# Seven constant fills issued from ScalarE's DMA queue at the end of its visit, not from SyncE's between its loads

## Chip, cores and metric

One Trainium2 chip, one core. The metric is the device time of one execution in microseconds. The median of three executions of the kernel before is 1958.09 us (1955.14 to 1965.4).

## What is computed

Two blocks of a metaformer over x, (16, 128, 32, 32) in float32: 16 images, 128 channels, 1024 positions. The work around the change is in the first block's mixer; the slots that are filled belong to its expert layer.

```python
x = x + _L0_conv_ref(_ln_c(x), ...)      # mixer of block 1
t = _to_tokens(x)
t = t + _L0_ffn_ref(_ln_t(t), ...)       # 8 experts, top 2 of each token
x = _from_tokens(t, x)
x = x + _L1_conv_ref(_ln_c(x), ...)      # 7x7 depthwise convolution
t = t + _L1_ffn_ref(_ln_t(t), ...)       # 8 experts, capacity 2560
...
# in the mixer, for each image:
y = sigmoid(relu(x.mean((2, 3)) @ se_w1.T + se_b1) @ se_w2.T + se_b2)
out32 = x * y                            # gate per channel
gus_out = einsum('pyx,bcyx->bpc', gus, out32)
logits = einsum('bcyx,bcyxk->byxk', sig, sigp) / c     # 3x3 neighbours
out_csa = einsum('byxk,bcyxk->byxc', softmax(logits), ffp)
z = einsum('oi,biyx->boyx', down_w, concat([gus_out, out_csa]))
# then a norm of z per image and channel and a leaky ReLU
```

## The kernel before, and the names that matter

The program is written by hand for each engine, with semaphores between them; the order on each engine and each DMA queue is the order of the code. SP (SyncE) and ACT (ScalarE) each have a hardware DMA queue of their own; POOL (GpSimd) has a software queue for indirect DMAs.

**The first stage** is a software pipeline over eight pairs of images. Every engine has a function `visit(i, s, front, mid, back)`, which `pipeline` calls for i = 0 to 8. Visit i does the front of pair i (transpose, norm, gate, attention over 3x3 neighbours), the middle of pair i-1 (the product z, `product(j)` for its eight slices j) and the back of pair i-2 (norm of z, residual, transpose to tokens, routing logits). After visits 4 and 7 (`ROUTED`) a group of tokens is routed to experts: DVE works out slots, and ACT two weights (`weights(r)`).

**SP in a visit** issues: the prefetch of the next pair of x into `xc` (L445, after PE has read the old one); the residual images `xr` (L451); two edge copies (L456, L457), after `xs_ready`; then sixteen loads of 64 KB each, eight for each image, that lay out the attention's result again, `g2r` from `g2n` (L461). DVE frees them two by two (`g2_ready`, after L1604). At the end of visits 1 to 7 comes the fill, `fill_slots` (L433).

**Who needs `g2r`.** PE's `product(0)` of visit i+1 runs sixteen matmuls (L807), waits until all sixteen loads of visit i have landed (`g2r_in`), and closes the slice with two matmuls at L811. Its other seven slices, and the transposes of the next pair (L824), come behind this wait in PE's order.

**The fills.** `slots[m]` is a table in HBM, one row of 134 words (536 bytes) for each place of an expert tile of token group m. Its rows get a constant (`fill`, one row in each SBUF partition) before POOL scatters token rows into them (`send`, L683), so that places without a token are marked. A fill DMA writes `rows` rows from each of 128 partitions. Groups 0 and 1 are filled by the seven fills of the pipeline, by the table `FILLS`: 40, 36 and 28 rows for group 0 at visits 1 to 3, 26 rows each for group 1 at visits 4 to 7. POOL waits for `fill_out0` and `fill_out1` before its first send to each group. Group 2 is filled later in small pieces beside the experts (`FILLS_BESIDE`), which the change leaves as they are.

**ACT in a visit** copies PSUM banks, applies the activations, and ends with `z_out(7)` (L1195). In visits 2 to 5 it then issues eight writes of convolution taps to HBM (`taps`, L1269, 112 KB each). After visits 4 and 7 `weights(r)` follows (L1277). Its first work of the next visit is `z_norm` (L1171), which waits for DVE's scale (L1486).

**POOL** keeps at most eight sends in flight (`SENDS_AHEAD`): a send waits until the one eight before it has landed.

Of the kernel before, what the change touches and what calls it, by code (L numbers as in the profile page):

```python
# [12 lines left out]
P = 128  # L13
# [108 lines left out]
G_PAIRS = tuple(-(-(2 * n + E8 - 1) // (2 * PT)) * PT for n in G_BLOCKS)  # L122
# [21 lines left out]
ROW_W = P + 6  # L144
# [31 lines left out]
def metaformer(nc, x, se_w1, se_b1, se_w2, se_b2, down_w, gus, moe_wg, moe_w1, moe_w2, moe_w3, moe_b3,  # L176
               codebook, conv_bias, gate_w, ffn_w1, ffn_b1, ffn_w2, ffn_b2, out):
    hid = se_w1.shape[0]
    with ExitStack() as ctx:
        sems = {}  # L180

        def sem(name):
            if name not in sems:
                sems[name] = ctx.enter_context(nc.semaphore(name))
            return sems[name]
# [38 lines left out]
        fill = arena.take(ROW_W)  # L224
# [113 lines left out]
        def scratch(name, *shape):  # L338
            return nc.dram_tensor(name, shape, F32, kind="Internal").ap()

        slots = [scratch(f"slots_{g}", G_PAIRS[g] * PAIR, ROW_W) for g in range(GROUPS)]
# [42 lines left out]
        def other_weights(T):  # L384
            return w13_other[MIXED_PAIRS.index(T) % 3]

        inverse, next_place = gp[1][:, 0:E8 * CT], zp[0][:, 0:E8 * CT]
        UNUSED = 2 * TOKENS + 1
        HOTS = [(blk, k) for blk in range(NBLK) for k in range(2)]
# [16 lines left out]
        def _(sp):  # L406
# [24 lines left out]
            def fill_slots(m, first, rows):  # L431

                sp.dma_start(slots[m].rearrange("(p r) w -> p r w", p=P)[:, bass.ds(first, rows), :],  # L433
                             fill.rearrange("p (a w) -> p a w", a=1).to_broadcast([P, rows, ROW_W])
                             ).then_inc(sem(f"fill_out{m}"), 16)

            part = G_PAIRS[1] // 2
            FILLS = {1: (0, 0, 40), 2: (0, 40, 36), 3: (0, 76, 2 * G_PAIRS[0] - 76),
                     **{i: (1, part * (i - 4), part) for i in range(4, 8)}}

            def visit(i, s, front, mid, back):
                if front and not (isinstance(i, int) and i == PAIRS - 1):

                    sp.wait_ge(sem("f1_done"), 2 * i + 2)
                    sp.dma_start(xc, x[bass.ds(2 * i + 2, 2)].rearrange("b c p -> c b p")).then_inc(sem("x_in"), 16)  # L445
                if mid:

                    for b in range(2):
                        if back:
                            sp.wait_ge(sem("x1_ready"), 2 * (i - 2) + b + 1)  # L450
                        sp.dma_start(xr[b], x[bass.ds(2 * (i - 1) + b, 1)].rearrange("b c p -> c (b p)")  # L451
                                     ).then_inc(sem(f"res_in{b}"), 16)
                if front:
                    sp.wait_ge(sem("xs_ready"), i + 1)
                    to, src = (z.rearrange("p b k c -> p (b k) c")[:, :, 0:P] for z in (edge_x, xs[s]))
                    sp.dma_start(to[0:IMG, 0:2 * KB - 1], src[0:IMG, 1:2 * KB]).then_inc(sem("expert_in0"), 16)  # L456
                    sp.dma_start(to[P - IMG:P, 1:2 * KB], src[P - IMG:P, 0:2 * KB - 1]).then_inc(sem("expert_in0"), 16)  # L457
                    for b in range(2):
                        for k in range(KB):
                            sp.wait_ge(sem("g2_ready"), 4 * (2 * i + b) + k // 2 + 1)  # L460
                            sp.dma_start(g2r[s][16 * k:16 * k + 16, b].rearrange("a j c -> a j c"), g2n[:, k, :]  # L461
                                         ).then_inc(sem("g2r_in"), 16)
                if i in FILLS:
                    if i == 1:
                        sp.wait_ge(sem("pool_const"), 1)
                    fill_slots(*FILLS[i])

            pipeline(sp, visit, aside=aside)


# [113 lines left out]
            for turn in range(NBLK // TURN4):  # L584
                sp.wait_ge(sem("norm4_ready"), turn + 1)
                part = slice(TURN4 * turn, TURN4 * turn + TURN4)
# [579 lines left out]
        def _(act):  # L1166
# [22 lines left out]
            def visit(i, s, front, mid, back):  # L1189
# [74 lines left out]
                if 2 <= i < 6:  # L1264

                    act.wait_ge(sem("taps_made"), 1)
                    for n in range(IMG // 4):
                        col = IMG // 4 * (i - 2) + n
                        act.dma_start(taps[bass.ds(col, 1)].rearrange("i c y x -> (i c) y x"),  # L1269
                                      tap_line[:, :, bass.ds(IMG - 1 - col, IMG)]).then_inc(sem("taps_out"), 16)  # L1270

            def weights(r):

                act.wait_ge(sem("gap"), r + 1)
                first, blocks = (G_FIRST + (0, GB))[r], (G_BLOCKS + (GB, GB))[r]
                part = slice(first, first + blocks)
                A(weight[:, 0, part], top[:, 2, 0:blocks], ACT.Sigmoid)  # L1277
                A(weight[:, 1, part], top[:, 2, 0:blocks], ACT.Sigmoid, scale=-1.0).then_inc(sem("weighed"), 1)
# [32 lines left out]
            def last_images(b):  # L1311
# [5 lines left out]
                if b:  # L1317
                    act.wait_ge(sem("lg_done"), PAIRS)
                    A(logits[:, NBLK - 2 * KB:NBLK, :], zp[0][:, 0:2 * KB * E8].rearrange("p (k e) -> p k e", e=E8), ACT.Copy
                      ).then_inc(sem("lg_raw"), 1)  # L1320

            pipeline(act, visit, weights)
            for T, g, n in PAIR_LIST:
                if T in LAST_TURN:
                    last_images(LAST_TURN.index(T))
                hidden_out(T, T % 2)
                if T < NP - 1:
                    tok_t_out(T + 1, 1 - T % 2)
                if T < NP - 2:
                    tok_n_out(T + 2)  # L1330
                if T in LAST_SCALE:
                    z_norm(PAIRS + 1, 1, LAST_SCALE.index(T))
                if T == LAST_RANKS:
                    weights(2)
                if T in NORM_AT:
                    c, blk, end = NORM_AT[T]
                    normalise(c + 1, blk, blk + 2, end)
# [44 lines left out]
            for turn in range(EARLY):  # L1382
                router(turn)
            weights(GROUPS)
            for turn in range(EARLY, NBLK // KB // 2):
                router(turn, turn == NBLK // KB // 2 - 1)
# [689 lines left out]
```

## Time and profile of the kernel before

| | |
|---|---|
| median of three executions | 1958.09 us |
| the profiled execution | 1961.98 us |
| its span, first to last instruction | 1960.2 us |
| PE busy | 1639.0 us (84%) |
| DVE, POOL, ACT busy | 1128.2, 877.7, 780.3 us |
| mean granted TensorE clock | 0.938 |
| SP's queue (q1) | 193452 packets, 195.11 MB |
| ACT's queue (q10) | 33792 packets, 12.06 MB |

All further rows come from this one profiled execution; times in them are microseconds from the start of its span. PE is the matrix engine's matmuls, SPq and ACTq are the DMA issues of SP and ACT, which are not counted as busy time. "Idle before" is the time an engine stood still ahead of an instruction, with what ended it. A DMA issue's duration is that of the issue on its engine, not that of the transfer.

### The profile page before, as it was taken

Reading aid. Unit: us, or ns where it says so; the run is one execution under the profiler, and the core shown is the slowest. Engines: PE = TensorE matmul, PEld = TensorE weight load, DVE = VectorE, ACT = ScalarE, POOL = GpSimd, SP = SyncE. Lnnn points to the kernel's source line nnn. Section 1 sums busy time; section 2 is a strip of 40 time slices with the busy share of each in tenths; the row PEclk is TensorE's granted clock in tenths of the full one; section 3 lists DMA queues with packets and bytes.
Section 4 is the critical chain, followed back from the end, with each engine's and each line's share of the span. In section 5 each row is a group of like instructions: output and inputs, shape, how many; then the busy total and the mean of one; then the engine's idle time right before and its main releaser. Section 6 shows DMA issues by size and latency. Waiting matters only on the chain.

```text
span 1960.2 us, 34868 instructions
## 1 busy us (share of the span) xinstructions
PE 1639.0 (84%) x10117; PEld 1423.8 (73%) x10117; DVE 1128.2 (58%) x4190; ACT 780.3 (40%) x1779; POOL 877.7 (45%) x920
## 2 busy tenths in 40 slices
PE   5898899798999998999999973995788778777734
PEld 5787888687888897889989973994785555555522
DVE  4376678668757644567668756777882111111168
ACT  4323333233254443455545642027684333333312
POOL 3000000765077777777764451000007777777710
PEclk9999999899999999999999996997898999999955
DMA  4275456645767785676766656843002222222168
GB/s 149 62 129 94 103 94 118 125 124 116 159 175 186 192 206 158 199 213 211 213 200 214 210 156 154 173 109 135 1 4 53 67 65 66 64 65 65 54 240 288
DMA packets 255060, 265.10 MB, mean 135 GB/s; under 512 B 68292, under 2 KB 224767, under 8 KB 252204
## 3 DMA queue, kind: packets, MB, share of 16 engines
q1 hardware_dynamic: 193452, 195.11, 39.1%
q0 software_dynamic: 27648, 55.88, 9.6%
q10 hardware_dynamic: 33792, 12.06, 2.3%
q8 instruction: 82, 1.34, 0.3%
q14 instruction: 86, 0.70, 0.1%
HBM read 165.73 MB, written 86.46 MB: 129 GB/s over the span
## 4 chain that ended last, share of the span: by engine, by line
PE 52%; POOL 16%; DVE 11%; issue 9%; DMA 5%; ACT 4%; DVEq 1%; SPq 1%; POOLq 0%; ACTq 0%
PE tp L945 10%; PE zp L807 9%; POOL results L763 6%; POOL arena L749 6%; PE gp L1140 4%; PE gp L980 3%; PE zp L980 3%; PE tp L887 2%; PE zp L945 2%; DMA results<-arena 2%; PE zp L1111 1%; PE gp L903 1%; POOL slots L683 1%; POOL results L715 1%; PE zp L811 1%
## 5 line engine op out<-in xcount | busy, mean ns | idle before, releaser
L683 POOL DMA_INDIRECT slots<-arena x256 | 257.8, 1007 | 464.6 <-DVE arena L1711 323.9
L715 POOL DMA_INDIRECT results<-arena x280 | 280.2, 1001 | 145.8 <-DVE arena L1796 75.4
L945 PE MATMUL tp<-arena 128*128 128x256 f32 x1280 | 320.1, 381 | 7.0 <-DVE arena L1815 5.6
L749 POOL DMA_INDIRECT arena<-table,arena x160 | 153.2, 958 | 215.0 <-DVE arena L1991 166.6
L945 PEld LDWEIGHTS tp<-arena 128*128 128x128 f32 x1280 | 224.3, 191 | 28.4 <-DVE arena L1815 6.3
L807 PE MATMUL zp<-arena 128*128 128x256 f32 x1024 | 235.7, 384 | 10.3 <-ACT arena L1195 10.0
L807 PEld LDWEIGHTS zp<-arena 128*128 128x128 f32 x1024 | 193.4, 192 | 37.1 <-ACT arena L1195 11.7
L1282 ACT ACTIVATE arena<-tp 128x512 f32<-128x512 f32 x140 | 83.6, 597 | 267.3 <-PE tp L945 241.0
L1815 DVE SCALAR_TENSOR_TENSOR arena<-tp,arena 128x256 f32<-128x256 f32 (+1 forms) x304 | 127.6, 460 | 105.0 <-PE tp L945 71.4
L1409 ACT ACTIVATE arena<-tp,arena 128x512 f32<-128x512 f32 x160 | 109.9, 687 | 174.5 <-PE tp L1124 174.4
L763 POOL DMA_INDIRECT results<-arena x160 | 156.6, 979 | 49.8 <-issue 47.5
L2016 DVE TENSOR_TENSOR arena<-zp,arena 128x512 f32<-128x512 f32 x40 | 27.7, 692 | 247.6 <-PE zp L1111 247.6
L1111 PEld LDWEIGHTS zp<-arena 128*128 128x128 f32 x1280 | 151.8, 195 | 21.3 <-issue 21.3
L1124 PE MATMUL tp<-arena 128*128 128x512 f32 x320 | 159.1, 623 | 0.8 <-ACT arena L1402 0.8
L1111 PE MATMUL zp<-arena 128*128 128x128 f32 x1280 | 151.2, 277 | 0.0
L1297 ACT ACTIVATE arena<-arena 128x128 f32<-128x128 f32 x280 | 123.5, 499 | 28.3 <-DMA arena<-slots 28.3
L980 PEld LDWEIGHTS gp<-arena 128*128 128x128 f32 x840 | 106.4, 195 | 4.8 <-issue 1.6
L980 PEld LDWEIGHTS zp<-arena 128*128 128x128 f32 x840 | 104.2, 192 | 5.6 <-issue 2.4
L980 PE MATMUL gp<-arena 128*128 x840 | 107.3, 279 | 1.0 <-issue 0.8
L980 PE MATMUL zp<-arena 128*128 x840 | 105.9, 276 | 0.6 <-issue 0.4
L1104 PEld LDWEIGHTS gp<-arena 128*128 128x128 f32 x160 | 17.6, 144 | 116.7 <-DVE arena L2003 116.2
L1104 PE MATMUL gp<-arena 128*128 128x128 f32 x160 | 27.3, 294 | 84.1 <-DVE arena L2003 83.6
(322 smaller groups left out, 3145.9 us busy)
## 6 DMA issues: line engine op xcount, KB each, us to landing
arena<-in_L_ffn_W SPq DMA_DIRECT2D x304, 192.0 KB
arena<-slots SPq DMA_DIRECT2D x140, 134.0 KB
arena<-results SPq DMA_DIRECT2D x16, 1024.0 KB, 7.0
arena<-results SPq DMA_DIRECT2D x32, 512.0 KB, 5.0
arena<-taps SPq DMA_DIRECT2D x64, 224.0 KB, 4.6
table<-arena SPq DMA_DIRECT2D x4, 2144.0 KB
arena<-in_x SPq DMA_DIRECT2D x8, 1024.0 KB, 8.7
arena<-arena SPq DMA_DIRECT2D x128, 64.0 KB
```

What stands on the lines that cost most here:

```text
L683: g.indirect_dma_start(slots[r], bass.IndirectOffsetOnAxis(ap=slot[:, k, blk:blk + 1].bitcast(U32), axis=0), rows[:, blk, :], None, bounds ...
L715: g.indirect_dma_start(results, bass.IndirectOffsetOnAxis(ap=row_at[:, q:q + 1].bitcast(U32), axis=0), y_tiles[:, q, :], None, bounds_chec ...
L749: g.indirect_dma_start(quad_in[m][:, q, :], None, table, bass.IndirectOffsetOnAxis(ap=token_at[:, tile:tile + 1].bitcast(U32), axis=0)).th ...
L763: g.indirect_dma_start(results, bass.IndirectOffsetOnAxis(ap=result_at[:, tile:tile + 1].bitcast(U32), axis=0), y_quad[Q % 2][:, q, :], No ...
L807: t.matmul(dst, wg[:, j, k, :], xs[c][:, :, k, 0:P], start=(k == 0), stop=False)
L945: return t.matmul(dst, w13[:, p, n, at], tok_t[u], start=True, stop=True)
L980: m = t.matmul(y_ps[u][:, P * q:P * q + P], act_h[u][:, c, P * q:P * q + P], m2_s[:, bass.ds(experts[q], 1), c, :], start=(c == 0), stop=( ...
L1111: m = t.matmul(zp[u][:, P * q:P * q + P], hid_t[u][:, c, P * q:P * q + P], fw2[s][:, c, :], start=(c == 0), stop=(c == FC1 - 1))
L1124: t.matmul(tp[c // 2][:, 512 * (c % 2):512 * (c % 2) + 512], fw1[s][:, P * c:P * c + P], quad_t[u], start=True, stop=True).then_inc(sem("h ...
L1297: last = A(tok_n[T % 2][:, q, :], src[:, 0:P], ACT.Identity, bias=src[:, SHIFT:SHIFT + 1], scale=src[:, RSTD:RSTD + 1])
L1409: A(hid_t[u][:, c, :], tp[c // 2][:, 512 * (c % 2):512 * (c % 2) + 512], ACT.Gelu, bias=fb1[s][:, c:c + 1]).then_inc(sem("hid_t_ready"), 1)
L1815: last = v.scalar_tensor_tensor(out=act_h[u][:, c, at], in0=g_ps[c][:, at], scalar=b3_s[:, bass.ds(e, 1), c:c + 1].rearrange("p a c -> p ( ...
```

## The change

The table `FILLS` moves up to a place that both SP and ACT see. SP's visit no longer issues a fill. ACT's visit issues the same DMA, with the same rows, the same semaphore and, in visit 1, the same wait for `pool_const`, after everything else in the visit: behind `z_out(7)` and, in visits 2 to 5, behind the eight tap writes. `fill_slots` stays on SP for `FILLS_BESIDE`. The first part of the diff is in SP's visit, the second in ACT's.

```diff
             def visit(i, s, front, mid, back):
...
-                if i in FILLS:
-                    if i == 1:
-                        sp.wait_ge(sem("pool_const"), 1)
-                    fill_slots(*FILLS[i])
...
             def visit(i, s, front, mid, back):
...
                         act.dma_start(taps[bass.ds(col, 1)].rearrange("i c y x -> (i c) y x"),
                                       tap_line[:, :, bass.ds(IMG - 1 - col, IMG)]).then_inc(sem("taps_out"), 16)
+
+                if i in FILLS:
+                    if i == 1:
+                        act.wait_ge(sem("pool_const"), 1)
+                    m, first, rows_of = FILLS[i]
+                    act.dma_start(slots[m].rearrange("(p r) w -> p r w", p=P)[:, first:first + rows_of, :],
+                                  fill.rearrange("p (a w) -> p a w", a=1).to_broadcast([P, rows_of, ROW_W])
+                                  ).then_inc(sem(f"fill_out{m}"), 16)
```

## Rows read from the trace of the kernel before

**Rows 1.** Page: the span, and the chain that ended last, by engine.
```profile
span 1960.2 us, 34868 instructions
PE 52%; POOL 16%; DVE 11%; issue 9%; DMA 5%; ACT 4%; DVEq 1%; SPq 1%; POOLq 0%; ACTq 0%
```

**Rows 2.** Busy time by stretches (length, then each engine, clock, DMA): visit 7.
```profile
445.00:506.00 61.00, 55.11 (x328) 49.17 (x328) 48.79 (x178) 21.80 (x36) 24.85 (x24) 1.00 0.50 102
```

**Rows 3.** Waits of PE, then of DVE, 60:545 us: total, times, longest.
```profile
PE zp L811 <- DMA arena<-arena: 17.1, 7, 5.5
...
PE gp L903 <- DMA arena<-arena: 6.8, 1, 6.8
...
DVE arena L1602 <- PE gp L904: 48.9, 29, 4.1
```

**Rows 4.** Chain of work in time order (start, us, what), ends of visits 1, 6, 7.
```profile
122.33 0.43 PE zp L811 x2
...
443.40 2.50 DMA arena<-arena
...
445.95 0.70 PE zp L811 x2
446.65 3.45 PE zp L807 x16
...
506.52 0.70 PE zp L811 x2
```

**Rows 5.** Timeline of SP (start, us, line): fills L433 and issues around them.
```profile
119.12 0.59 SPq L433 DMA_DIRECT2D slots<-arena  x1
128.43 2.28 SPq L445 DMA_DIRECT2D arena<-in_x  x1
...
317.41 0.39 SPq L445 DMA_DIRECT2D arena<-in_x  x1
...
438.59 5.41 SPq L461 DMA_DIRECT2D arena<-arena  x8
444.05 0.60 SPq L433 DMA_DIRECT2D slots<-arena  x1
...
450.93 2.77 SPq L451 DMA_DIRECT2D arena<-in_x  x2
```

**Rows 6.** DMA issues, 100:530 us: count, KB each, median us to landing.
```profile
slots<-arena SPq DMA_DIRECT2D x4, 1742.0 KB, 16.9
...
slots<-arena SPq DMA_DIRECT2D x1, 2680.0 KB, 23.2
```

**Rows 7.** Timeline of ACT (idle before in brackets) at the ends of visits.
```profile
112.21 0.38 ACT L1195 ACTIVATE arena<-zp 128x256 f32<-128x256 f32 x1 [3.39 <-PE zp L811]
...
173.87 5.72 ACTq L1269 DMA_DIRECT2D taps<-arena  x8
...
310.42 2.38 ACT L1171 ACTIVATE arena<-arena 128x1024 f32<-128x1024 f32 x2 [2.77 <-DVE arena L1486]
...
436.76 0.38 ACT L1195 ACTIVATE arena<-zp 128x256 f32<-128x256 f32 x1 [3.40 <-PE zp L811]
...
497.73 0.38 ACT L1195 ACTIVATE arena<-zp 128x256 f32<-128x256 f32 x1 [3.40 <-PE zp L811]
```

**Rows 8.** Chain of work in time order: end of visit 2, beside tap writes.
```profile
180.57 2.82 DMA arena<-arena
```

**Rows 9.** Timeline of POOL: two sends that are eight apart, beside visit 6's fill.
```profile
445.05 0.98 POOL L683 DMA_INDIRECT slots<-arena  x1 [0.30 <-issue]
...
458.72 0.98 POOL L683 DMA_INDIRECT slots<-arena  x1 [3.07 <-DMA slots<-arena]
```

**Rows 10.** PE's timeline, busy time with clock (0.50), and chain: end of visit 3.
```profile
245.53 0.70 PE L811 MATMUL zp<-arena 128*128 128x256 f32 x2 [2.91 <-DMA arena<-arena]
...
246.39:249.80 3.41, 3.41 (x10) 2.70 (x9) 3.17 (x3) 1.31 (x2) 0.00 (x0) 0.50 1.22 154
...
246.23 5.14 PE zp L807 x16
```

More of the change, by code:

```diff
@@ L385, in other_weights @@
             return w13_other[MIXED_PAIRS.index(T) % 3]
+        part = G_PAIRS[1] // 2
+        FILLS = {1: (0, 0, 40), 2: (0, 40, 36), 3: (0, 76, 2 * G_PAIRS[0] - 76),
+                 **{i: (1, part * (i - 4), part) for i in range(4, 8)}}
         inverse, next_place = gp[1][:, 0:E8 * CT], zp[0][:, 0:E8 * CT]
@@ L435, in fill_slots @@
                              ).then_inc(sem(f"fill_out{m}"), 16)
-            part = G_PAIRS[1] // 2
-            FILLS = {1: (0, 0, 40), 2: (0, 40, 36), 3: (0, 76, 2 * G_PAIRS[0] - 76),
-                     **{i: (1, part * (i - 4), part) for i in range(4, 8)}}
             def visit(i, s, front, mid, back):
```

## The prediction, made before the changed kernel was run

> **What bounds the kernel now.** I read the chain of work that ended last first: PE holds 52% of it, and DMA 5% [rows 1]. The fills are issued at the ends of visits 1 to 7 of the first stage, so the next view is the busy time of one visit: PE works 55.11 of 61.00 us there, which makes this stage PE's own [rows 2]. What PE still waits for is in its list of waits over the whole stage. Only two of its lines name a DMA: L903 once, 6.8 us, and L811 seven times, 17.1 us in total [rows 3]. L811 is the last product of the first output slice, and it needs the `g2r` loads (L461) of the visit before. The chain at the end of visit 6 shows it: the last load leaves SP at 443.40, lands 2.50 us later, PE goes on at 445.95 [rows 4]. So the join of two visits is a serial path: DVE's last division, SP's issue, the landing, PE. What lengthens the landing lengthens the kernel one for one.
>
> The fills themselves are on no such path. In SP's list each stands behind the sixteen loads of its visit, and what follows it on the queue is the prefetch of x (L445) and the two residual loads (L451) [rows 5]. Neither PE's list nor DVE's, whose longest wait is for PE, has a line for these loads [rows 3]. The fill is a large transfer: 23.2 us from issue to landing for the first (2680 KB), a median of 16.9 for the four of 1742 KB [rows 6].
>
> **What the change takes away: nothing from the path.** SP loses seven issues of 0.6 us [rows 5] after its last load of a visit, before a wait. The loads of x and the residuals no longer stand behind 17 to 23 us of fill; they land earlier, and nobody is late for them now. So this part is worth 0. It would be worth something only if the prefetch were awaited; PE's list shows no such wait [rows 3].
>
> **What it adds to ScalarE.** One issue per visit, some 0.65 us, at the end of the visit. Behind it stands the next visit's L1171, which waits for DVE: the shortest such wait is 2.77 us, after visit 4, where tap writes and `weights(0)` come first [rows 7]. So 7 x 0.65 = 4.6 us hide under that wait; with the cover gone they would cost these 4.6 us. The added wait for `pool_const` moves over from SP; POOL meets it in its set-up. POOL's sends have no more to wait for either: the last fill starts earlier than now, and its slots are first written after slots are assigned.
>
> **What it moves: the fill goes ahead of the loads.** This is the part that decides. ScalarE ends a visit earlier than SP. After visit 1 its last copy ends at 112.21 + 0.38 = 112.59, after visit 6 at 437.14, after visit 7 at 498.11 [rows 7]; SP issued the fills at 119.12 and 444.05 [rows 5]. The eight loads of the second image (438.59 to 444.00) thus all leave behind the fill, on another queue but through the same DMA engines. In visits 2 to 5 ScalarE first issues eight tap writes, until 173.87 + 5.72 = 179.59 in visit 2, so only two or three loads follow the fill.
>
> The trace of before has no load of this kind beside a fill. Its cost is bounded by two rows. From below: the loads beside tap writes landed in 2.82 us [rows 8] against 2.50 without [rows 4], so 0.3 us. From above: POOL's sends, on a queue of their own, beside the fill issued at 444.05. POOL keeps eight sends in flight, so the send at 458.72, late by 3.07 us, waited for the one issued at 445.05 [rows 9]. That send took 13.7 us, nearly as long as the fill; without a fill none is waited for at the pace of 1.29 us, so it lands within 8 x 1.29 = 10.3 us. A load held like that lands with the fill: 112.59 + 23.2 = 135.8 against 122.33 now, 437.14 + 16.9 = 454.0 against 445.95, 498.11 + 16.9 = 515.0 against 506.52 [rows 4]. That is 13.5 + 8.1 + 8.5 = 30 us.
>
> I take a value between. The first x load behind fill 1 took 2.28 us to issue, to 130.71, where the one behind the fill of visit 4 took 0.39; the residual loads behind fill 6 took until 453.70 [rows 5]. So the queue is full for 130.71 - 119.12 = 11.6 us with the large fill and 453.70 - 444.05 = 9.65 us with a small one, and I assume that loads on the other queue get through when that ends, 2.50 us later: 112.59 + 11.59 + 2.50 = 126.7 (4.35 late), 437.14 + 9.65 + 2.50 = 449.3 (3.34 late), 498.11 + 12.15 = 510.3 (3.74 late). Sum 11.4 us. It is nearer to the sends than to the taps, because a tap's queue never backs up like a fill's. For the four joins with taps I take twice the 0.32 us seen there, 2.6 us in all: the fill begins only when the taps are through, about when the loads are.
>
> **The clock.** After PE had waited 2.91 us the granted clock stood at 0.50 for 3.41 us, that is 1.2 instead of 2.4 GHz, and sixteen matmuls took 5.14 us [rows 10] instead of 3.45 [rows 4]: 1.69 us lost. The waits at L811 average 17.1 / 7 = 2.4 us; 3 to 4 us more make three of them longer than that one. 3 x 1.69 = 5.1 us; bounds 0 and 7 x 1.69 = 11.8.
>
> **Sum.** 11.4 + 2.6 + 5.1 = 19.1 us. The profiled execution took 1961.98 us (span 1960.2, the rest around it), so 1981.1 for one like it. It lies 3.9 us above the median of three, 1958.09; on the median, 1977.2 us.
>
> **Rivals.**
> (1) No change. If the engines share finely between queues, eight loads pass the fill as they pass the taps. Price 7 x 0.3 = 2 us, up to some 8 us with part of the clock: 1958 to 1966. For it: the taps cost little, the loads stay within SBUF, while sends and fill both write HBM. Against it: the sends of rows 9. It decides if a load behind a fill lands in under 3.5 us. The Trainium skill (DMA: Bandwidth & Descriptors, section "Queues, rings and completion order") says that each DMA engine takes turns between its queues, packet by packet, which speaks for this rival; by that rule alone the result would be about 1960. The rows of the sends do not look like such turns.
> (2) The loads cannot even be issued. If the fill holds what makes descriptors for both queues until the queue is no longer full, seven of eight loads go out only afterwards, at 5.41 / 8 = 0.68 us each [rows 5]. After visits 1, 6 and 7: 4.7 us on top of the landings above, so 9.1 + 8.0 + 8.4 = 25.5 us; after visits 2 to 5, 179.59 + 9.65 + 0.7 + 2.5 = 192.4 against 180.57 + 2.82 = 183.4 [rows 7, 8], 9.0 each, 36 us; seven clock windows, 11.8. Together 73 us: 2031. Against it: beside taps SP's issues kept their pace. The Trainium skill (Perfetto Trace Analysis, section "DMA Instruction — HWDGE (DVE, Sync)") says that one generator of descriptors is shared by the issuing engines and locked until all those of one DMA are made, which speaks for it; by that rule the result would be about 2030. No row of before shows the two queues beside a fill.
> (3) Faster. SP's freed queue lets x and the residuals land up to 17 us sooner. It pays only from the point where a wait for them appears on PE or DVE, and there is none [rows 3]; what is left is a clock window or two that vanish, 3 us: 1955.
> That the fills stay on SP's queue can be excluded: 208 x 128 = 26624 packets move to the other one.
>
> **How the numbers follow.** About 0.5%, 9.8 us, is what a measurement of this kernel can tell from no change. Forecast 0.48, of which 0.04 ends under 9.8 us; rival 1, 0.32; rival 2, 0.17; rival 3, 0.03. So faster 0.03, same 0.32 + 0.04 = 0.36, slower 0.44 + 0.17 = 0.61. The range must hold the forecast with its upper bound (30 + 2.6 + 5.1 = 38: 1996) and rival 1, from 1955; I extend it to 2010 for a milder form of rival 2, in which only a third of the 36 us at the taps' joins is paid. The likeliest case alone: 1968 to 1996.
>
> **What would show it.** In the changed kernel's trace: 26624 packets less on SP's queue, as many more on ScalarE's; PE's waits at L811 from 17.1 to some 31 us, the three longest at the ends of visits 1, 6 and 7; no new idle time ahead of L1171 that ends with an issue; L461's issues still near 0.6 us (else rival 2, with single issues of 7 us and more); some more stretches at 0.50 of the clock. I am wrong if waits at L811 stay at 17 us (rival 1), or if anything ran late for x, the residuals or the fills, for instance POOL at its first sends.

## The result, and the profile after

The changed kernel takes 2027.38 us (median of three, 2025.22 to 2031.06) against 1958.09: a ratio of 1.0337, 95% interval 1.0305 to 1.0369. It is 69 us slower, outside the range of the prediction. Its profiled execution took 2031.06 us, 69.1 more than that of before. Lines that follow the moved table are four lower: L811, L807, L461 and L1171 of before are L807, L803, L461 and L1167 now; the fill is L1272, on ScalarE.

The page after: the span, the DMA queues (packets, MB, share of 16 engines), and the chain that ended last, by engine.

```profile
span 2029.3 us, 34868 instructions
...
q1 hardware_dynamic: 166716, 180.84, 32.2%
...
q10 hardware_dynamic: 60528, 26.33, 7.0%
...
PE 50%; POOL 18%; issue 10%; DVE 10%; DMA 7%; ACT 4%; SPq 1%; DVEq 1%; POOLq 0%; ACTq 0%
```

The change did what it says: 193452 - 166716 = 26736 packets left SP's queue and 60528 - 33792 = 26736 came to ScalarE's, which are the 26624 rows and their semaphore writes. DMA rose from 5% of the chain [rows 1] to 7%.

All of the loss lies in the first stage. Its end, PE's first transposes for the experts, moves from 543.45 to 612.35 us, 68.9 later. In it, PE's list of waits (60 to 611 us: total, times, longest) answers to [rows 3]:

```profile
PE zp L807 <- DMA arena<-arena: 69.8, 8, 12.4
...
PE gp L899 <- DMA arena<-arena: 5.9, 1, 5.9
```

The wait for the `g2r` loads went from 17.1 to 69.8 us. PE's timeline shows it join by join (start, duration, what, in brackets the idle time before it and what ended it):

```profile
130.35 1.22 PE L807 MATMUL zp<-arena 128*128 128x256 f32 x2 [7.37 <-DMA arena<-arena]
202.10 1.22 PE L807 MATMUL zp<-arena 128*128 128x256 f32 x2 [10.39 <-DMA arena<-arena]
272.38 1.22 PE L807 MATMUL zp<-arena 128*128 128x256 f32 x2 [9.00 <-DMA arena<-arena]
345.37 1.22 PE L807 MATMUL zp<-arena 128*128 128x256 f32 x2 [9.57 <-DMA arena<-arena]
425.64 1.22 PE L807 MATMUL zp<-arena 128*128 128x256 f32 x2 [11.37 <-DMA arena<-arena]
501.41 1.22 PE L807 MATMUL zp<-arena 128*128 128x256 f32 x2 [12.45 <-DMA arena<-arena]
572.56 1.22 PE L807 MATMUL zp<-arena 128*128 128x256 f32 x2 [8.34 <-DMA arena<-arena]
```

Before, the same view has no wait at join 1 and 2.14, 2.91, 2.04, 5.51, 1.76 and 1.37 us at joins 2 to 7. So the three joins without taps (1, 6, 7) cost 28.2 - 3.1 = 25.0 us more, the four with taps 40.3 - 12.6 = 27.7 more. The two matmuls behind the wait take 1.22 us at every join, where they took 0.70 at most joins before: PE comes back at half clock (1.2 instead of 2.4 GHz). The granted clock shows it. The first row is the stretch behind join 3 (length; busy time of PE, PEld, DVE, ACT, POOL with counts; granted clock; DMA share; GB/s). The next two are the stage as one window, before and then after:

```profile
272.40:278.00 5.60, 5.60 (x13) 4.52 (x14) 0.00 (x0) 0.00 (x0) 0.00 (x0) 0.50 0.78 90
```

```profile
60.00:545.00 485.00, 429.01 (x2455) 381.06 (x2454) 333.37 (x1293) 150.17 (x251) 104.35 (x104) 0.98 0.56 113
```

```profile
60.00:611.60 551.60, 444.16 (x2449) 392.25 (x2447) 333.94 (x1294) 148.85 (x248) 101.99 (x102) 0.91 0.47 100
```

PE's busy time for the same work rises by 15.2 us with the clock down from 0.98 to 0.91, while DVE's stays. The account is then 25.0 + 27.7 + 15.2 = 67.9 of the 68.9 us.

Where a load spends the time is in the chain of work in order of time (start, us, what), here at the end of visit 6, against [rows 4]:

```profile
486.37 0.38 SPq L461
...
486.79 1.34 SPq L461
...
490.23 0.56 SPq L461
...
490.83 10.53 DMA arena<-arena
...
501.41 1.22 PE zp L807 x2
502.62 5.54 PE zp L803 x16
```

The last load leaves SP 490.79 - 486.37 = 4.42 us after DVE's last division, where it was 1.75 before (441.60 to 443.35), and then needs 10.53 us to land instead of 2.50. The sixteen matmuls behind it take 5.54 us instead of 3.45. At joins 1 to 7 the last landing takes 8.78, 11.07, 9.47, 10.32, 11.07, 10.53 and 7.10 us. So the larger part is the landing, and a smaller one, at joins 1, 6 and 7 alone, a slower issue.

The DMA view of three short windows at the end of visit 7 (queue: packets, MB, share) shows why the landing takes so long. The fill was issued at 556.79, and SP issued seven loads within the first window, 557 to 565 us, which has one queue in it. The others are 566 to 569 and 569 to 572 us:

```profile
q10 hardware_dynamic: 2449, 1.31, 113.1%
...
q10 hardware_dynamic: 679, 0.36, 80.9%
q1 hardware_dynamic: 332, 0.15, 41.7%
...
q1 hardware_dynamic: 833, 0.42, 94.5%
q10 hardware_dynamic: 42, 0.02, 2.1%
```

For eight microseconds the engines moved 2449 pieces of the fill (306 per us) and not one of a load. The first load packet moves at 566.3, 9.5 us after the issue of the fill; at joins 1 and 6 it moves at 122.4 and 490.7, 9.6 and 9.1 us after it. Then the two queues advance together, at first with two pieces of the fill for one of a load, and when the fill is nearly done the loads have the engines. The Trainium skill (DMA: Bandwidth & Descriptors, section "Queues, rings and completion order") has each engine take turns between its queues; the second window agrees in that both queues move, the first does not, so for these eight microseconds the measurement decides against it. The same section says that a DMA's semaphore write lands only after every earlier write of that engine, on all its queues; the late landings agree in direction, and no run here separates this from the missing packets.

SP's queue is not the only one that stands still. At the end of visit 6 POOL issues seven sends from 474 to 481 us, before the fill, and seven more from 483 to 490, behind it. In the first of these windows the software queue moves 160 packets; in the second the fill has the engines alone:

```profile
q0 software_dynamic: 160, 0.34, 18.2%
...
slots<-arena POOLq DMA_INDIRECT x7
```

```profile
q10 hardware_dynamic: 2258, 1.21, 121.4%
...
slots<-arena POOLq DMA_INDIRECT x7
```

At the joins with taps, where most loads leave ahead of the fill, the standstill is not complete: from 193 to 201 us, at join 2, 288 load packets move beside 2266 pieces of the fill.

ScalarE pays nothing. Its timeline at the end of visit 6, against [rows 7]:

```profile
481.53 0.37 ACTq L1272 DMA_DIRECT2D slots<-arena  x1
491.80 2.37 ACT L1167 ACTIVATE arena<-arena 128x1024 f32<-128x1024 f32 x2 [9.89 <-DVE arena L1490]
```

The issue takes 0.37 us, and L1167 still waits for DVE.

### The profile page after: what moved, and what is told of

It is laid out like the page before. It is cut to its first block, busy times and chain, and to the rows that moved or that the text cites. A ratio compares the mean times of both kernels' runs of the same rounds, so it can differ in the third digit from the quotient of the medians.

```text
span 2029.3 us, 34868 instructions
## 1 busy us (share of the span) xinstructions
PE 1671.7 (82%) x10117; PEld 1444.4 (71%) x10117; DVE 1127.7 (56%) x4190; ACT 780.9 (38%) x1779; POOL 878.0 (43%) x920
## 3 DMA queue, kind: packets, MB, share of 16 engines
q1 hardware_dynamic: 166716, 180.84, 32.2%
q10 hardware_dynamic: 60528, 26.33, 7.0%
## 4 chain that ended last, share of the span: by engine, by line
PE 50%; POOL 18%; issue 10%; DVE 10%; DMA 7%; ACT 4%; SPq 1%; DVEq 1%; POOLq 0%; ACTq 0%
PE tp L941 10%; PE zp L803 9%; POOL arena L745 8%; POOL results L759 7%; PE gp L1136 4%; DMA arena<-arena 4%; PE gp L976 3%; PE zp L976 3%; PE tp L883 2%; PE zp L941 2%; DMA results<-arena 2%; PE zp L807 2%; POOL slots L679 1%; PE gp L899 1%; POOL results L711 1%
## 5 line engine op out<-in xcount | busy, mean ns | idle before, releaser
L803 PE MATMUL zp<-arena 128*128 128x256 f32 x1024 | 247.2, 397 | 10.3 <-ACT arena L1191 10.0
L941 PEld LDWEIGHTS tp<-arena 128*128 128x128 f32 x1280 | 224.4, 191 | 28.6 <-DVE arena L1819 6.3
L803 PEld LDWEIGHTS zp<-arena 128*128 128x128 f32 x1024 | 202.3, 201 | 41.4 <-ACT arena L1191 11.7
L1819 DVE SCALAR_TENSOR_TENSOR arena<-tp,arena 128x256 f32<-128x256 f32 (+1 forms) x304 | 127.4, 460 | 103.1 <-PE tp L941 68.9
L2020 DVE TENSOR_TENSOR arena<-zp,arena 128x512 f32<-128x512 f32 x40 | 27.7, 691 | 265.5 <-PE zp L1107 265.5
L1120 PE MATMUL tp<-arena 128*128 128x512 f32 x320 | 172.1, 667 | 0.8 <-ACT arena L1406 0.8
L1107 PEld LDWEIGHTS zp<-arena 128*128 128x128 f32 x1280 | 153.8, 196 | 24.2 <-issue 24.2
L976 PEld LDWEIGHTS gp<-arena 128*128 128x128 f32 x840 | 107.7, 197 | 4.5 <-issue 1.3
L976 PEld LDWEIGHTS zp<-arena 128*128 128x128 f32 x840 | 104.3, 192 | 5.7 <-issue 2.5
L807 PE MATMUL zp<-arena 128*128 128x256 f32 x128 | 42.6, 416 | 69.8 <-DMA arena<-arena 69.8
L1120 PEld LDWEIGHTS tp<-arena 128*128 128x128 f32 x320 | 61.7, 214 | 48.2 <-issue 47.2
```

Of the source, the lines that this page charges most:

```text
L803: t.matmul(dst, wg[:, j, k, :], xs[c][:, :, k, 0:P], start=(k == 0), stop=False)
L941: return t.matmul(dst, w13[:, p, n, at], tok_t[u], start=True, stop=True)
L976: m = t.matmul(y_ps[u][:, P * q:P * q + P], act_h[u][:, c, P * q:P * q + P], m2_s[:, bass.ds(experts[q], 1), c, :], start=(c == 0), stop=( ...
L1107: m = t.matmul(zp[u][:, P * q:P * q + P], hid_t[u][:, c, P * q:P * q + P], fw2[s][:, c, :], start=(c == 0), stop=(c == FC1 - 1))
L1120: t.matmul(tp[c // 2][:, 512 * (c % 2):512 * (c % 2) + 512], fw1[s][:, P * c:P * c + P], quad_t[u], start=True, stop=True).then_inc(sem("h ...
L1819: last = v.scalar_tensor_tensor(out=act_h[u][:, c, at], in0=g_ps[c][:, at], scalar=b3_s[:, bass.ds(e, 1), c:c + 1].rearrange("p a c -> p ( ...
```

## The experiments

The theory: the loads are late because the fill's writes fill the DMA engines ahead of them, so the order of issue is the whole cost. The rivals: the cost lies in ScalarE's queue or in its issues; or in the maker of descriptors that SP and ScalarE share. All ratios are against the kernel before on the same chip. Unless a text says otherwise, an edit starts from the changed kernel. Join 1 is the end of visit 1, and so on.

**1. The same queue, the other order.** ScalarE waits until the loads of its visit have landed before it issues the fill.

```diff
                 if i in FILLS:
+                    act.wait_ge(sem("g2r_in"), 256 * (i + 1))
```

> The changed kernel, but ScalarE waits until all sixteen g2r loads of the visit have landed before it issues the fill; queue and engine stay ScalarE's. Theory A (the fill stands ahead of the loads in time, and that alone costs): PE's waits at the last product of a first slice fall from 69.8 us back to about 17, the time to 1955 to 1967 us. Theory B (a fill on ScalarE's queue costs by itself, by ScalarE's issues or by traffic beside x and the residuals): it stays above 1990.

Measured: 1965.09 us, ratio 1.0012 (0.9994 to 1.0031). PE's waits, then ScalarE at the end of visit 6:

```profile
PE zp L807 <- DMA arena<-arena: 16.1, 7, 4.9
```

```profile
450.71 0.37 ACTq L1273 DMA_DIRECT2D slots<-arena  x1
452.02 2.37 ACT L1167 ACTIVATE arena<-arena 128x1024 f32<-128x1024 f32 x2 [10.07 <-DVE arena L1491]
```

One wait takes the whole loss back while the fill stays on ScalarE's queue. Within this interval the queue and the issuing engine are worth nothing, and the order against the loads is the whole loss. The freed queue of SP brought nothing either.

**2. The fill ahead of the loads, on the other queue.** In the kernel before, SP issues the fill ahead of the second image's loads.

```diff
                         for k in range(KB):
+                            if b == 1 and k == 0 and i in FILLS:
+                                if i == 1:
+                                    sp.wait_ge(sem("pool_const"), 1)
+                                fill_slots(*FILLS[i])
```

> The kernel before, with the fill left on SyncE's queue but issued ahead of the eight loads of the second image, as soon as the first of these is free. If a queue of its own gives the loads some relief in the changed kernel, this must be slower than it: in one queue the loads land behind the whole fill, at 16 to 23 us from its issue, seven joins late by 8 to 15 us each, with the clock 2040 to 2065 us. If the queue makes no difference, 2020 to 2035 us as in the changed kernel.

Measured: 2054.03 us, ratio 1.0471 (1.0435 to 1.0507); waits for loads 93.6 us in total, 10.31 to 16.32 at the seven joins. The chain after fill 1, then ScalarE's timeline in visit 2:

```profile
115.83 0.39 SPq L433
...
116.26 11.30 SPq L465
...
131.62 6.04 DMA arena<-arena
```

```profile
193.45 15.76 ACTq L1269 DMA_DIRECT2D taps<-arena  x8
209.26 2.37 ACT L1171 ACTIVATE arena<-arena 128x1024 f32<-128x1024 f32 x2 [15.43 <-issue]
```

On the fill's own queue the first load cannot be issued for 11.30 us, and the waits come to 93.6 us instead of 69.8. That does not show that a second queue helps, since the order differs too: here the fill leaves 1.4 us later against the loads at joins 1, 6 and 7, and at joins 2 to 5 it leaves ahead of all eight loads. Counted from the issue of the fill, PE goes on after 21.9, 18.9 and 15.9 us at joins 1, 6 and 7, and after 17.5, 19.9 and 15.8 in the changed kernel.

The eight tap issues of ScalarE, on the other queue, take 15.76 us instead of 5.72 [rows 7]. This agrees with the Trainium skill (Perfetto Trace Analysis, section "DMA Instruction — HWDGE (DVE, Sync)"), by which the issuing engines share one generator of descriptors that is locked until those of one DMA are made. In the changed kernel no issue of a load takes longer than 1.47 us, so there such a lock does not show.

**3. A queue that is neither SP's nor ScalarE's.** The fills of group 0 go out from POOL's software queue, in DMAs of four rows, at the ends of visits 1 to 3; those of visits 4 to 7 stand where they stood before.

```diff
+            at = 0
+            for i, n_rows in ((1, 40), (2, 36), (3, 28)):
+                pool.wait_ge(sem("z_ready"), 8 * i)
+                for _ in range(n_rows // 4):
+                    g.dma_start(slots[0].rearrange("(p r) w -> p r w", p=P)[:, at:at + 4, :],
+                                fill.rearrange("p (a w) -> p a w", a=1).to_broadcast([P, 4, ROW_W])
+                                ).then_inc(sem("fill_out0"), 16)
+                    at += 4
```

> The kernel before, with the fills of visits 1 to 3 issued by POOL on its software queue, in DMAs of 4 rows, as soon as ScalarE has ended the visit; the fills of visits 4 to 7 stay on SyncE behind its loads. Theory G (what holds the loads is a descriptor generator that SyncE and ScalarE share): POOL makes its own descriptors, so the loads pass, PE's waits at the ends of visits 1 to 3 stay near 0, 2 and 3 us, 1955 to 1970 us. Theory T (the DMA engines are full with the fill's writes, from whatever queue): these three waits rise to 7 to 10 us as in the changed kernel, 1982 to 1998 us.

Measured: 1998.04 us, ratio 1.018 (1.0155 to 1.0205). PE's timeline at joins 1 to 4:

```profile
136.29 1.22 PE L817 MATMUL zp<-arena 128*128 128x256 f32 x2 [11.44 <-DMA arena<-arena]
211.86 1.22 PE L817 MATMUL zp<-arena 128*128 128x256 f32 x2 [14.35 <-DMA arena<-arena]
284.46 1.22 PE L817 MATMUL zp<-arena 128*128 128x256 f32 x2 [11.62 <-DMA arena<-arena]
350.27 0.70 PE L817 MATMUL zp<-arena 128*128 128x256 f32 x2 [2.01 <-DMA arena<-arena]
```

Three joins with a fill ahead of the loads wait 11 to 14 us; the fourth, whose fill comes behind them, waits 2. No SP or ScalarE instruction issued these fills, so what makes descriptors for those two is not needed for a loss of this size. The picture is another one, though. In the DMA view of 118 to 126 us, at join 1, load packets move all along beside the fill's:

```profile
q0 software_dynamic: 372, 1.26, 84.4%
q1 hardware_dynamic: 523, 0.24, 26.4%
```

SP's issues take up to 1.62 us there instead of 0.60, and the last load needs 11.70 us to land. So this run has no standstill, and does not tell what makes the one in the changed kernel. Against the maker of descriptors that SP and ScalarE share, as its only cause, stand the rows of visit 6 above, where POOL's sends stood still as well; that it has a part in it is not excluded.

**4. Half of each fill.** ScalarE issues the first half of the rows, SP the second half behind its loads.

```diff
+                if i in FILLS:                      # SP, behind the loads
+                    m, first, rows_of = FILLS[i]
+                    fill_slots(m, first + rows_of // 2, rows_of - rows_of // 2)
...
                     m, first, rows_of = FILLS[i]
+                    rows_of = rows_of // 2
```

> The changed kernel, with half of each fill's rows issued by ScalarE at the new place and half by SyncE behind its loads at the old one. If loads wait until the fill's queue is no longer full, a half fill (13 to 20 rows), of which a good part fits into the queue at once, holds them 1 to 4 us: 1968 to 1988 us. If they are held in proportion to the rows: 1990 to 1997. If each fill has a fixed price: 2020 or more.

Measured: 2001.27 us, ratio 1.0207 (1.0173 to 1.0241), between the bands. The joins split: those without taps fell from 7.37, 12.45 and 8.34 us to 3.38, 3.93 and 2.21, those with taps hardly, from 10.39, 9.00, 9.57 and 11.37 to 9.15, 7.52, 7.82 and 10.54. What holds the joins with taps was open.

**5. The fill in small DMAs.** ScalarE issues it four rows at a time.

```diff
-                    act.dma_start(slots[m]...[:, first:first + rows_of, :], ...)
+                    for at in range(first, first + rows_of, 4):
+                        n = min(4, first + rows_of - at)
+                        act.dma_start(slots[m]...[:, at:at + n, :], ...)
```

> The changed kernel, with each fill issued by ScalarE as DMAs of 4 rows one after the other. If one generator of descriptors is shared and held for one DMA at a time, SyncE's loads get in between two pieces, each waits for one piece at most (512 descriptors, below 2 us), and most of the loss goes: under 1990 us. If it is the DMA engines that are full with the fill's writes, pieces change nothing: 2015 to 2035 us (ScalarE's further issues may add up to 2 us at a join with tap writes).

Measured: 2005.54 us, ratio 1.0222 (1.019 to 1.0254), again between the bands; waits 47.2 us, 5.03 to 10.41 at the joins. Ten such DMAs take ScalarE 10 us to issue; spread out like this they let some load packets through (450 beside 3108 of the fill from 114 to 123 us), but not early enough.

**6. An eighth of the bytes.** ScalarE writes the last 64 bytes of each row, SP the other 472 behind its loads.

```diff
-                    act.dma_start(slots[m]...[:, first:first + rows_of, :], ...)
+                    act.dma_start(slots[m]...[:, first:first + rows_of, ROW_W - 16:ROW_W], ...)
```

> The changed kernel, with each row of a fill written in two parts: ScalarE at the new place writes the last 64 bytes of as many rows (the same number of descriptors, an eighth of the bytes), SyncE behind its loads the other 472 bytes. If slow writes that back up hold the loads, there is nothing to back up: PE's waits at the last product of a first slice total 17 to 28 us, the time 1960 to 1980. If it is the number of descriptors to be made ahead of the loads: 50 us and more, 2005 to 2030.

Measured: 2008.27 us, ratio 1.0234 (1.0209 to 1.026); waits 55.4 us. The time is in the band for the number of pieces, but the joins split again. An eighth of the bytes in as many pieces took 8.6 to 13.9 us to land (14.4 to 21.0 with whole rows), so at this size the bytes count too. Joins 1, 6 and 7 wait 3.42, 5.31 and 2.83 us, less than half of what they wait with whole rows. The joins with taps wait up to 12.20, with SP's second part right behind the loads, so the next runs took the suspects apart.

**7. Taps away from the half fill.** As run 4, with the taps issued by SP behind its loads.

```diff
+                if 2 <= i < 6:                      # SP, behind the loads
+                    sp.wait_ge(sem("taps_made"), 1)
+                    for n in range(IMG // 4):
+                        sp.dma_start(taps[...], ...)
...
-                if 2 <= i < 6:                      # ScalarE, ahead of its fill
-                    ...
```

> Each fill in two halves as in e3_half (ScalarE the first half at the end of its visit, SP the second half behind the loads), and the taps of visits 2 to 5 issued by SP behind the second image's loads, so that ScalarE's queue holds the half fill alone. Theory X (the taps that lie right ahead of the half fill on the same queue lengthen the writing that holds the loads): the waits at joins 2 to 5 fall from 9.15, 7.52, 7.82 and 10.54 us to 2 to 5 us each, the sum of TensorE's waits for loads from 45.9 to 20 to 27 us, the time to 1965 to 1980 us. Theory Y (SP's second half right behind the loads is what lengthens those waits): joins 2 to 5 stay at 7 to 11 us, the time at 1995 to 2005 us.

**8. SP's half a visit later.** As run 4, with SP's half behind the residual loads of the next visit.

```diff
+                if i - 1 in FILLS:                  # SP, behind the residual loads
+                    m, first, rows_of = FILLS[i - 1]
+                    fill_slots(m, first + rows_of // 2, rows_of - rows_of // 2)
```

> As e3_half, but SP's half of each fill goes out a visit later, behind that visit's first loads and the residual loads, and not right behind the second image's loads. Theory X (taps and half fill on ScalarE's queue together hold the loads): joins 2 to 5 stay at 7 to 11 us each, the time at 1995 to 2007 us. Theory Y (SP's half right behind the loads lengthens them): joins 2 to 5 fall to 2 to 5 us, the time to 1972 to 1985 us.

**9. Whole fills, taps away.** The changed kernel, with the taps on SP as in run 7.

> The changed kernel (whole fills on ScalarE), with the taps of visits 2 to 5 issued by SP behind the second image's loads. Theory X (the loads wait for the writes ahead of them, and a whole fill alone is enough for 7 to 12 us): joins 2 to 5 stay at 7 to 12 us, as joins 1, 6 and 7 of the changed kernel without taps, the time at 2015 to 2030 us. Theory Z (the taps are the larger part at joins 2 to 5): these fall to 2 to 5 us each, the time to 1990 to 2005 us.

Measured, with the joins read from PE's timelines as above:

| | joins 1, 6, 7 | joins 2 to 5 | waits in all | us | ratio |
|---|---|---|---|---|---|
| changed kernel | 7.37, 12.45, 8.34 | 10.39, 9.00, 9.57, 11.37 | 69.8 | 2027.38 | 1.0337 (1.0305 to 1.0369) |
| 9: whole, no taps ahead | 7.50, 11.09, 8.03 | 10.07, 8.36, 7.48, 10.07 | 63.9 | 2021.86 | 1.0313 (1.0289 to 1.0336) |
| 4: half, taps ahead | 3.38, 3.93, 2.21 | 9.15, 7.52, 7.82, 10.54 | 45.9 | 2001.27 | 1.0207 (1.0173 to 1.0241) |
| 8: half, SP's half later | 3.49, 3.69, 1.95 | 9.04, 7.83, 7.42, 11.18 | 45.9 | 1998.99 | 1.0196 (1.0175 to 1.0217) |
| 7: half, no taps ahead | 3.34, 4.13, 2.22 | 4.84, 3.20, 2.70, 3.56 | 25.3 | 1976.46 | 1.0077 (1.0058 to 1.0097) |

Runs 7 and 8 fell as theory X had it: moving SP's half changes nothing, moving the taps takes joins 2 to 5 of the half fill down to where the others are. But run 7 moves two things at once, since without the taps ScalarE issues its fill earlier. At join 2 the half fill leaves at 186.37 in run 4, 0.94 us ahead of the last load, and at 180.44 in run 7, 7.52 us ahead of it:

```profile
186.37 0.71 ACTq L1278 DMA_DIRECT2D slots<-arena  x1
```

```profile
180.44 0.38 ACTq L1278 DMA_DIRECT2D slots<-arena  x1
```

Counted from there, PE goes on after 10.8 us in run 4 and after 12.3 us in run 7. And in the trace of the changed kernel the last piece of a tap before join 2 moves at 191.82, while PE goes on at 202.10: for most of the wait the fill alone is ahead. So it can be that the taps cost only by putting off the fill until the last load is about to leave; that their own writes lengthen the wait is not shown. With a whole fill, run 9 waits nearly as long as the changed kernel, there with all eight loads behind the fill.

**10. Twice the bytes in a piece.** The constant stands twice in a row in SBUF, so that a piece of the fill covers two rows (a small table moves elsewhere to make room).

```diff
-        fill = arena.take(ROW_W)
+        fill2 = arena.take(2, ROW_W)
+        fill = fill2[:, 0, :]
...
-                    act.dma_start(slots[m]...[:, first:first + rows_of, :],
-                                  fill...to_broadcast([P, rows_of, ROW_W])
+                    act.dma_start(slots[m]...[:, first:first + rows_of, :]
+                                  .rearrange("p (a r) w -> p a (r w)", r=2),
+                                  fill2...to_broadcast([P, rows_of // 2, 2 * ROW_W])
```

> The changed kernel (whole fills on ScalarE, behind the taps), with the constant held twice in a row in SBUF, so that each piece of a fill covers two rows (1072 bytes) and not one (536): half as many pieces, the same bytes, the same time of issue. If the number of pieces sets how long the writing holds the loads, the fills land in about 8 to 12 us instead of 14 to 21, TensorE's waits for loads fall from 69.8 us to 35 to 50, and the time is 1990 to 2008 us. If the bytes set it, waits stay at 65 to 72 us and the time at 2020 to 2032 us.

Measured: 1996.37 us, ratio 1.0186 (1.0159 to 1.0212). The fills in the DMA view (count, KB each, us to landing): of the changed kernel, of run 4, of this run.

```profile
slots<-arena ACTq DMA_DIRECT2D x1, 2680.0 KB, 21.0
```

```profile
slots<-arena ACTq DMA_DIRECT2D x1, 1340.0 KB, 11.7
```

```profile
slots<-arena ACTq DMA_DIRECT2D x1, 2680.0 KB, 11.9
```

Half the bytes in 2560 pieces land in 11.7 us, all the bytes in 2560 pieces in 11.9, all in 5120 in 21.0. Between 536 and 1072 bytes the number of pieces sets the time; that bytes count below 536 was seen in run 6. The waits follow it: 42.1 us in all, 3.25, 4.83 and 3.47 at joins 1, 6 and 7, about as with half a fill, and 6.47 to 7.95 at joins 2 to 5, where the taps still stand ahead.

**11 to 13. Fills behind the loads, and the taps too.** The rows of before had a longest wait of 5.5 us at a join with taps, so in the kernel before SP issues the taps, behind its loads and ahead of its fill (11, the edit of run 7); then also every second load of the second image goes to ScalarE (12); then run 11 with pieces of two rows (13).

> The kernel before, with the tap writes of visits 2 to 5 issued by SyncE behind its loads and ahead of the fill, not by ScalarE ahead of the last loads. If order behind the loads is what counts, the small price of the taps goes as well: PE's waits at the ends of visits 2 to 5 fall from 2.1, 2.9, 2.0 and 5.5 to some 1.8 us each, and one or two stretches of half clock with them: 5 to 9 us faster. If the taps cost nothing there, no change.

> As the kernel with the taps on SyncE, and every other load of the second image issued by ScalarE, which is idle at the end of a visit; so nothing large is ahead of the loads on either queue, and the last load leaves one or two issues (0.65 us each) sooner. Seven joins shorter by 0.7 to 1.5 us on top of the taps' gain: 9 to 18 us faster than the kernel before. If the two queues hold each other even with small loads, no gain over the taps alone.

> The kernel before with its fills on SP behind the loads, the taps on SP ahead of them (as in e7_taps_sp) and pieces of two rows. No fill stands ahead of a load here, so whatever sets the length of a fill, nothing on the path changes against e7_taps_sp: 1950 to 1957 us by either reading; under 1948 us would say that shorter fills help other work, POOL's sends for instance.

Measured: 1952.98 us, ratio 0.9957 (0.9944 to 0.9969) for 11; 1955.89, 0.9969 (0.9955 to 0.9983) for 12; 1956.34, 0.9965 (0.995 to 0.998) for 13. PE's waits of run 11 in the first stage:

```profile
PE zp L818 <- DMA arena<-arena: 11.1, 7, 2.2
```

They fall from 17.1 to 11.1 us, the longest from 5.5 to 2.2. Run 11 beats both kernels by a little; 12 and 13 add nothing that these intervals can tell from it, though 9 to 18 us had been expected of 12. Where no load stands behind a fill, the length of a fill is worth nothing that these runs can tell.

## Why the prediction was wrong

- **What bounds the kernel.** Held: the join is a serial path of DVE, SP, landing and PE, and the whole change is read from it.
- **Nothing gained on SP, nothing lost on ScalarE.** Held: run 1 has the fill on ScalarE and costs nothing, and L1167 waits for DVE as before.
- **The joins without taps.** The direction held, the term was mis-sized: 11.4 us predicted, 25.0 measured. The step that failed is the end of "I take a value between": that loads get through when the fill's queue is no longer full, "2.50 us later". The moment came near: first load packets move 9.6, 9.1 and 9.5 us after the fill's issue, where 11.59, 9.65 and 9.65 were taken; whether a full queue is the reason no run shows. The 2.50 us failed: all eight loads have piled up by then and move beside the rest of the fill, so the last one lands 7.9, 10.7 and 6.2 us after the first packet. The bound from POOL's sends, "a load held like that lands with the fill", gave 30 us, and was the nearer row. At joins 6 and 7 it hits: the fills land at 481.53 + 18.7 = 500.2 and 556.79 + 14.4 = 571.2, PE goes on at 501.41 and 572.56. At join 1 PE goes on at 130.35, 3.5 us before its fill lands.
- **The joins with taps.** Failed, and the largest miss: 2.6 us predicted, 27.7 measured. The step was that two or three loads behind a fill are about through when it begins. At join 2 the last load leaves SP at 190.99, right behind the fill (190.05), and lands 11.07 us later; at join 3 a single load leaves behind the fill (262.87 against 262.75), and PE waits 9.00 us. One load is enough, since `product(0)` needs all sixteen. Half a fill in the same place still costs 7.52 to 10.54 us a join (run 4).
- **The clock.** The mechanism held (5.54 us for sixteen matmuls, as [rows 10] had 5.14), the size followed the waits: all seven joins pay and not three. Sixteen matmuls lose 5.54 - 3.45 = 2.09 us at join 6 where [rows 10] gave 1.69; seven times that, as an estimate, is 14.6 of the 15.2 us measured, against 5.1 predicted and an upper bound of 11.8.
- **Rival 1** is gone: the shortest of the seven last landings is 7.10 us, where it wanted less than 3.5.
- **Rival 2** came within 4 us of the time (2031), but by another split than it claimed, so by luck. Its issues of 7 us are not there: the longest issue of L461 is 1.47 us, and slower issues add 2.7 us at join 6, where the landing adds 8.0. What it named is real elsewhere: in run 2 the other queue's issues do stall.

What stays open is why the DMA engines serve neither loads nor sends for some eight microseconds behind a fill on another queue, and then both queues. The runs show that the first load packet comes hardly later behind 5120 pieces (9.6 us after the fill's issue, at join 1) than behind 3328 (9.1 and 9.5), that it comes sooner behind half a fill (8.2, 5.6 and 5.1 us at joins 1, 6 and 7 of run 4), and that the loss needs neither ScalarE's queue nor its issue.

## What to carry to other kernels

Before a bulk DMA is moved to another queue, ask which small, awaited transfer it then goes ahead of: a queue of its own did not protect the loads here, and with the clock 52.7 us of added waits came to 69.3 us of time. Where all the small ones stand behind it, size it by the whole time of the bulk transfer, not by the time its queue is full: the last load landed from 3.5 us before to 1.3 us after the fill at joins 1, 6 and 7. Where one or two do, it still cost 9.0 to 11.4 us a join here, 4 to 9 us short of the fill's landing, since the consumer waits for all of them. If it must move, let the issuing engine wait for the small ones first, where it has idle time to wait in (run 1), and make its pieces longer (run 10, from 536 to 1072 bytes).

## What the hardware showed that I had not expected

- From 536 to 1072 bytes the number of pieces counted, not the bytes: 2560 pieces of either size landed in 11.7 and 11.9 us. With 64 bytes the bytes did count: 5120 pieces landed in 11.5 us instead of 21.0.
- With a fill ahead of them, loads of another queue got no packet for eight microseconds (2449 packets to none), and POOL's sends none for seven (2258 to none); then the loads got one for two of the fill's (332 to 679), and at last the engines (833 to 42).
- That standstill was hardly longer behind 5120 pieces than behind 3328: 9.6 us from issue to the first load packet against 9.1 and 9.5.
- A fill on SP's queue stretched ScalarE's eight tap issues to 15.76 us from 5.72, while a fill on ScalarE's queue held no issue of SP for more than 1.47.
- With a fill in DMAs of four rows from POOL's software queue PE waited 11.44 to 14.35 us for the loads, more than the 7.37 to 10.39 with a whole fill from ScalarE at the same joins, though load packets moved all along.
